# A selective-scan stage: one scan over both channel halves, the residual through TensorE, six of sixteen inflows on GpSimd

### What does this kernel compute?

```python
u, z = jnp.split(x @ in_w.T, 2, axis=-1)
u = silu(conv(u) + conv_b)
dbc = u @ xproj_w.T
dt = jax.nn.softplus(dbc[..., :dt_rank] @ dt_w.T + dt_b)
dA  = jnp.exp(dt[..., None] * A)
dBu = (dt * u)[..., None] * Bm[:, :, None, :]
h = dA_t * h + dBu_t                    # for every token, channel and state
y = einsum('bdn,bn->bd', h, C_t) + u * D
out = y * jax.nn.silu(z) @ out_w.T
...
return res + out_f + out_b              # x, forward, backward
```

### What was edited?

Each slot now spans two PSUM banks and holds the decays of both halves, so there are 2 slots of 1024 instead of 4 of 512, and one scan runs over the 1024 elements. The decay at the start of the second half is zero, and ScalarE adds the carried state of that half to the first inflow element by a small instruction of one column. The dt steps work on both halves at once and come one step later. The residual is added by TensorE as a product with the identity (doubled for the first of the two visits), and ScalarE copies the sum back. GpSimd makes six inflows, VectorE ten.

```diff
-BG = 4
-BY_G = (3, 5, 7, 9, 11, 13, 15)
+BG = 3
+BY_G = (1, 5, 7, 12, 14, 15)
-SLOTS = 4
+SLOTS = 2
...
-                pa = [bank(k, f"pa{i}") for i in range(SLOTS)]
+                pa = [bank(k, f"pa{i}", HF) for i in range(SLOTS)]
+                a0 = [sb(k, f"a0{i}", [P, NS]) for i in range(2)]
...
-                        order += [("decay", s, h) for h in range(HF)]
-                        if m + 1 < UNITS and n in (10, 11):
-                            order += [("square", m + 1, n - 10, h) for h in range(HF)]
-                        if m + 1 < UNITS and n == 12:
-                            order += [("relu", m + 1, h) for h in range(HF)]
+                        order.append(("decay", s))
+                        if m + 1 < UNITS and n in (11, 12):
+                            order.append(("square", m + 1, n - 11))
+                        if m + 1 < UNITS and n == 13:
+                            order.append(("relu", m + 1))
...
+                            pe.matmul(pq[:, kt * P:(kt + 1) * P], (ident if is_second(m) else ident2)[:, :],
+                                      bx[:, tiles_of_chunk(m).start + kt, :], start=True, stop=False)
                             for h in range(HF):
                                 i = pe.matmul(pq[:, kt * P:(kt + 1) * P], yz[:, h, kt * P:(kt + 1) * P],
-                                              wd[m % 2][:, W_O + h * D:W_O + (h + 1) * D], start=h == 0, stop=h == HF - 1)
+                                              wd[m % 2][:, W_O + h * D:W_O + (h + 1) * D], start=False, stop=h == HF - 1)
...
+                    def collect(m):
+                        act.wait_ge(s_op, m + 1)
+                        act.activation(flat(bx[:, tiles_of_chunk(m), :]), pq[:, :], ACT.Identity).then_inc(s_om, 1)
...
-                        for h in range(HF):
-                            i = turn["decay", s, h]
-                            if i >= SLOTS:
-                                act.wait_ge(s_taken, i - SLOTS + 1)
-                            act.activation(pa[i % SLOTS][:, :], dt[m % 2][:, h, :], ACT.Exp,
-                                           scale=wd[m % 2][:, W_A + h * NS + n:W_A + h * NS + n + 1]).then_inc(s_slot, 1)
+                        i = turn["decay", s]
+                        slot_free(i)
+                        rate = wd[m % 2][:, W_A:W_N]
+                        if after_other[i]:
+                            act.activation(pa[i % SLOTS][:, CH:CH + 1], zero[:, :], ACT.Identity)
+                        act.activation(pa[i % SLOTS][:, 0:CH], dt[m % 2][:, 0, :], ACT.Exp, scale=rate[:, n:n + 1])
+                        last = act.activation(pa[i % SLOTS][:, CH + 1:2 * CH], dt[m % 2][:, 1, 1:CH], ACT.Exp, scale=rate[:, NS + n:NS + n + 1])
+                        if not starts_scan(m):
...
+                            first = hh[s % HHS][:, 1, 0:1]
+                            last = act.activation(first, st[:, m % 2, n, 1:2], ACT.Identity, scale=a0[m % 2][:, n:n + 1], bias=first)
+                        last.then_inc(s_slot, 1)
...
-                        for h in halves:
-                            i = turn["decay", s, h]
-                            v.wait_ge(s_slot, i + 1)
-                            v.tensor_tensor_scan(hh[s % HHS][:, h, :], pa[i % SLOTS][:, :], hh[s % HHS][:, h, :],
-                                                 0.0 if first else st[:, m % 2, n, h:h + 1], ALU.mult, ALU.add).then_inc(s_taken, 1)
+                        i = turn["decay", s]
+                        v.wait_ge(s_slot, i + 1)
+                        v.tensor_tensor_scan(flat(hh[s % HHS][:, :, :]), pa[i % SLOTS][:, :], flat(hh[s % HHS][:, :, :]),
+                                             0.0 if starts_scan(m) else st[:, m % 2, n, 0:1], ALU.mult, ALU.add).then_inc(s_taken, 1)
```

More of the change, by code:

```diff
@@ L215, in layer0_mamba @@
                 sel = sb(k, "sel", [P, 2 * NS], BF16)
+                ident2 = sb(k, "ident2", [P, P])
+                zero = sb(k, "zero", [P, 1])
                 pre = sb(k, "pre", [P, 4, CH])
@@ L240, in load_vector @@
                     v.memset(eps[:, :], EPS).then_inc(s_eps, 1)
+                    v.memset(zero[:, :], 0.0)
                     v.memset(xt[:, :, 0:HALO], 0.0)
@@ L315, in layer0_mamba @@
                 pb = bank(k, "pb")
-                pa = [bank(k, f"pa{i}") for i in range(SLOTS)]
+                pa = [bank(k, f"pa{i}", HF) for i in range(SLOTS)]
+                a0 = [sb(k, f"a0{i}", [P, NS]) for i in range(2)]
                 pq = bank(k, "pq")
                 def handed():
-                    order = [("square", 0, f, h) for f in range(2) for h in range(HF)] + [("relu", 0, h) for h in range(HF)]
+                    order = [("square", 0, 0), ("square", 0, 1), ("relu", 0)]
                     for s in range(STEPS):
                         m, n = s // NS, s % NS
-                        order += [("decay", s, h) for h in range(HF)]
-                        if m + 1 < UNITS and n in (10, 11):
-                            order += [("square", m + 1, n - 10, h) for h in range(HF)]
-                        if m + 1 < UNITS and n == 12:
-                            order += [("relu", m + 1, h) for h in range(HF)]
+                        order.append(("decay", s))
[3 more added lines that the diff above has]
+                            order.append(("relu", m + 1))
                     return order
                 turn = {item: i for i, item in enumerate(handed())}
+                after_other = [item[0] == "decay" and (i < SLOTS or handed()[i - SLOTS][0] != "decay") for i, item in enumerate(handed())]
                 def dt_count(m):
-                    return turn["relu", m, HF - 1] + 1
+                    return turn["relu", m] + 1
                 def pre_count(k, j):
@@ L358, in is_second, with starts_scan, a0_count @@
                     return m // 2 % (NCH // B) >= NCH // B // 2
+                def starts_scan(m):
+                    return m // 2 % (NCH // B) == 0
+                def a0_count(m):
+                    return sum(not starts_scan(i) for i in range(m + 1))
                 def made(by, s):
@@ L401, in dt_project, with out_project @@
                                   start=True, stop=True).then_inc(s_din, 1)
[L403 to L412, removed]
+                    def out_project(m):
+                        pe.wait_ge(s_gate, m + 1)
+                        if m + 2 < UNITS:
+                            pe.wait_ge(s_ra, 2 * (m + 3))
+                        if m == UNITS - 2:
+                            pe.wait_ge(s_pre, pre_count(UNITS, 3))
+                        pe.wait_ge(s_om, m)
+                        for kt in range(4):
+                            pe.matmul(pq[:, kt * P:(kt + 1) * P], (ident if is_second(m) else ident2)[:, :],
+                                      bx[:, tiles_of_chunk(m).start + kt, :], start=True, stop=False)
                             for h in range(HF):
                                 i = pe.matmul(pq[:, kt * P:(kt + 1) * P], yz[:, h, kt * P:(kt + 1) * P],
-                                              wd[m % 2][:, W_O + h * D:W_O + (h + 1) * D], start=h == 0, stop=h == HF - 1)
-                        if of[-1] == 3:
-                            i.then_inc(s_op, 1)
+                                              wd[m % 2][:, W_O + h * D:W_O + (h + 1) * D], start=False, stop=h == HF - 1)
+                        i.then_inc(s_op, 1)
                     def prep(m, n):
@@ L425, in prep @@
                                 dt_project(m, n - 6)
-                        if m >= 2 and m - 2 < UNITS - 1 and n in (8, 9):
-                            out_project(m - 2, ((0, 1), (2, 3))[n - 8])
+                        if m >= 2 and n == 8:
+                            out_project(m - 2)
                         if m + 1 < UNITS:
@@ L460, in mamba_tensor @@
                         prep(0, n)
-                    spread_b(0)
-                    spread_b(1)
+                    for s in range(2):
+                        if s in BY_V:
+                            spread_b(s)
                     for s in range(STEPS):
@@ L522, in sigmoid, with z_squared, slot_free @@
                         act.activation(ab[:, :, :], ab[:, :, :], ACT.Sigmoid, scale=-1.0,
-                                       bias=keep[:, NCH + len(FACTORS):NCH + len(FACTORS) + 1]).then_inc(s_z2, 1)
-                        act.wait_ge(s_z2, m + 1)
+                                       bias=keep[:, NCH + len(FACTORS):NCH + len(FACTORS) + 1]).then_inc(s_zz, 1)
+                    def z_squared(m):
+                        act.wait_ge(s_zz, 2 * m + 1)
                         act.activation(ww[:, :, :], ab[:, :, :], ACT.Square).then_inc(s_zz, 1)
+                    def slot_free(i):
+                        if i >= SLOTS:
+                            act.wait_ge(s_taken, i - SLOTS + 1)
@@ L536, in relu_again @@
-                    def relu_again(m):
[L537 to L541, removed]
```

(114 more changed lines are left out.)

10 lines of the change are left out of this document (3 added, 7 removed).

### What did one profiled run look like?

How to read it: one execution, slowest core, us unless ns; L and a number is a source line. 1 busy time by engine, 2 the same in 40 slices (tenths; PEclk the granted TensorE clock), 3 DMA queues, 4 the chain that set the end, 5 groups by cost and what they waited for, 6 DMA issues and landing times.

```text
span 1604.2 us, 19704 instructions
## 1 busy us (share of the span) xinstructions
PE 1325.5 (83%) x6078; PEld 755.4 (47%) x6078; DVE 1250.6 (78%) x2004; ACT 968.3 (60%) x1797; POOL 1154.5 (72%) x677
## 2 busy tenths in 40 slices
PE   4578898888788888888888775898995999998994
PEld 3133333333333333333333332566995666665893
DVE  5299999999999999999999996433333776785875
ACT  4587777777777777777777653422553554552344
POOL 0199999999999999999999996340332544565473
PEclk9789999999999999999999998899997999997997
DMA  7223323223332323333232321330124200002043
GB/s 255 100 80 111 114 106 126 100 79 126 101 124 98 108 99 107 126 100 118 97 116 100 107 96 69 141 97 11 68 78 124 95 1 2 1 9 57 30 120 99
DMA packets 61240, 148.34 MB, mean 92 GB/s; under 512 B 7713, under 2 KB 32801, under 8 KB 51569
## 3 DMA queue, kind: packets, MB, share of 16 engines
q1 hardware_dynamic: 56368, 137.28, 25.0%
q0 software_dynamic: 4768, 9.81, 1.9%
HBM read 134.13 MB, written 18.56 MB: 95 GB/s over the span
## 4 chain that ended last, share of the span: by engine, by line
PE 31%; DVE 29%; ACT 18%; issue 14%; POOL 4%; DMA 1%; DVEq 0%; SPq 0%; POOLq 0%; ACTq 0%
DVE hh L659 14%; DVE hh L644 5%; ACT pa L578 4%; PE pq L375 4%; PE bank L1062 2%; PE bank L1058 2%; ACT L578 2%; PE bank L1072 2%; POOL hc L730 2%; PE bank L996 2%; PE py L454 2%; PE bank L986 2%; PE bank L987 2%; ACT uz L495 2%; PE pr L1494 1%
## 5 line engine op out<-in xcount | busy, mean ns | idle before, releaser
L730 POOL TENSOR_TENSOR hc<-hh,cs 128x1024 f32<-128x1024 f32 x256 | 599.1, 2359 | 26.6 <-DVE hh L659 22.5
L454 PE MATMUL py<-hc,ident 128*128 128x512 f32 x1024 | 490.6, 608 | 5.5 <-POOL hc L730 5.5
L659 DVE TENSOR_TENSOR_SCAN hh<-pa,st,hh 128x512 f32<-128x512 f32 x384 | 467.7, 1264 | 21.6 <-ACT pa L578 20.2
L578 ACT ACTIVATE pa<-dt,w 128x512 f32<-128x512 f32 x512 | 345.9, 685 | 225.8 <-DVE hh L659 224.7
L454 PEld LDWEIGHTS py<-hc,ident 128*128 128x128 f32 x1024 | 197.9, 196 | 221.5 <-issue 198.5
L720 POOL TENSOR_TENSOR hh<-dtu,bs 128x1024 f32<-128x1024 f32 x112 | 264.9, 2365 | 0.1
L644 DVE TENSOR_TENSOR hh<-dtu,pb 128x1024 f32<-128x1024 f32 x144 | 172.8, 1200 | 10.3 <-PE pb L441 8.6
L375 PE MATMUL pq<-xt,w 128*128 128x512 f32 x256 | 129.4, 632 | 45.7 <-ACT pre L487 20.2
L659 DVE TENSOR_TENSOR_SCAN hh<-pa,hh 128x512 f32<-128x512 f32 x128 | 148.0, 1203 | 8.4 <-ACT pa L578 8.3
L1183 POOL DMA_INDIRECT ytoken<-ysort,token x39 | 39.9, 1022 | 118.7 <-ACT ysort L1119 118.1
L375 PEld LDWEIGHTS pq<-xt,w 128*128 128x128 f32 x256 | 48.2, 198 | 121.5 <-issue 80.4
(11 more groups left out here) (268 smaller groups left out, 2492.9 us busy)
## 6 DMA issues: line engine op xcount, KB each, us to landing
cs<-bcrows SPq DMA_DIRECT2D x64, 1024.0 KB, 4.7
bs<-bcrows SPq DMA_DIRECT2D x16, 1024.0 KB, 5.7
bs<-bcrows SPq DMA_DIRECT2D x16, 768.0 KB, 6.4
rot<-in_rot SPq DMA_DIRECT2D x4, 1024.0 KB, 5.0
ysort<-ytoken SPq DMA_DIRECT2D x16, 256.0 KB, 4.5
wx<-in_l_w SPq DMA_DIRECT2D x4, 1024.0 KB, 10.2
wx<-in_l_w SPq DMA_DIRECT2D x1, 3072.0 KB, 11.4
xsorted<-in_pads SPq DMA_DIRECT2D x1, 2967.0 KB, 22.4
```

Of the source, the lines that this page charges most:

```text
L454: i = pe.matmul(py[:, h * CH:(h + 1) * CH], ident[:, :], hc[s % HCS][:, h, :], start=False, stop=n == NS - 1)
L578: act.activation(pa[i % SLOTS][:, :], dt[m % 2][:, h, :], ACT.Exp, scale=wd[m % 2][:, W_A + h * NS + n:W_A + h * NS + n + 1]).then_inc(s_s ...
L659: v.tensor_tensor_scan(hh[s % HHS][:, h, :], pa[i % SLOTS][:, :], hh[s % HHS][:, h, :], 0.0 if first else st[:, m % 2, n, h:h + 1], ALU.mu ...
L730: g.tensor_tensor(hc[s % HCS][:, :, :], hh[s % HHS][:, :, :], cs[j % 2][:, s % CG, :].unsqueeze(1).broadcast_to([P, HF, CH]), ALU.mult).th ...
```

### How fast was the old version?

| | |
|---|---|
| time, median of 3 (range) | 1606.32 us (1604.27 to 1610.1) |
| profiled execution | 1606.04 us, span 1604.2 us |
| busy: TensorE, VectorE | 1325.5 us, 1250.6 us |
| busy: ScalarE, GpSimd | 968.3 us, 1154.5 us |
| chain that ended last | PE 31%, DVE 29%, ACT 18%, issue 14%, POOL 4% |

### What was expected?

VectorE was taken to bound the scan stage: 53.8 us of work plus 3.2 us of waiting gives 57.0 us per unit, 0.7 us less, over 16 units 11 us, hence 1593 us, range 1574 to 1614.

### Did it help?

The edit cost 1.1% of the run time.

The changed kernel took 1624.9 us (median; 1618.57 to 1632.11) beside 1604.95 us for the kernel before in the same rounds: a ratio of 1.0113, 95% interval 1.0092 to 1.0134. It is slower by about 20 us where 1593 us had been forecast. The profiled execution took 1623.12 us, its span 1621.3 us.

What follows compares the result with a forecast made beforehand.

Steps and rivals of the forecast that it cites:

- VectorE, not GpSimd, sets the end.: Scan stage: GpSimd falls to 54.3 us per unit and no longer binds; VectorE, 53.8 us of work plus waiting, does.
- The work removed: VectorE's work per unit in the scan stage was to fall by about 1.6 us, to 53.8 us.
- The scan term: VectorE's scans: one of 1024 should save the second start, 0.12 us of 2.43 us, 1.9 us per unit.
- The starting point: Scan stage before the change: a unit lasts about 57.7 us, VectorE working about 55.4 and waiting about 2.3.
- The waiting: VectorE's waits in the scan stage, about 2.3 us per unit before, were taken as 3.2 us after the change.
- the two steps where the dt slots interleave: VectorE has only 1.2 us of other work while ScalarE makes decays, losing about 1 us at each step.
- that figure of the row: 0.48 us, taken as the delay between a scan's end and ScalarE's start on the next decays.
- The sigmoid's wait: The sigmoid with its table loads on ScalarE was still to cost about 1 us, though spread.
- TensorE's extra products for the residual: TensorE's four extra small products were expected to fit.
- The strongest way to the other side: ScalarE's longer queue meets halved slots at table loads: VectorE waits 6 us per unit, about 1640 us; slower by over 0.5%: 0.19.
- The forecast time: Whole kernel: 1593 us, range 1574 to 1614; chance of faster by over 0.5% 0.56, within 0.5% 0.25.

### Why was the prediction wrong?

**The main cause.** Two parts of the change, where the six inflows were put and the residual's way through TensorE and ScalarE, made VectorE wait longer than its saved work was worth. Moving the six inflows alone to states 1, 3, 5, 7, 9, 11 left 1625.2 us, the residual alone back on VectorE left 1622.9 us, both together gave 1592.2 us, where the changed kernel took 1624.9 us and the kernel before 1604.95 us. Both edits together cut VectorE's waits from 160 to 900 us from 54.8 to 22.6 us.

The traces show how. From step 8 of each unit (a unit has 16 steps, one per state) to its dt times u, two paths of about 24 us run side by side, and VectorE waits for the later one. One goes through ScalarE: its copy of the residual waited 0.88 us for TensorE and took 0.60 us ahead of the sigmoid and its two table loads, so scan 11 waited 1.96 us. The other is GpSimd's: it idled up to 1.02 us before each product of steps 6 to 8 and then had ten products in a row, those of states 12, 14 and 15 and dt times u among them. In the changed kernel's usual unit the first was the later one: GpSimd's ninth product waited 1.10 us for scan 13. With the residual back alone the second was: the ten products ran without a gap, and VectorE waited 1.99 us for dt times u.

That these two parts hold the loss is shown; how the second path came to be as long as the first is in part open. With the residual back alone TensorE's granted clock fell to 0.55 for a few steps and GpSimd's run began 1.2 us late behind it, so that by my estimate only 0.8 of the 1.99 us was GpSimd's own. And the new placement moves VectorE's inflows too, into gaps where it had waited 0.63 us for ScalarE.

**"VectorE, not GpSimd, sets the end."** Half right. By its sum GpSimd no longer binds: busy 97.7% of the 15 units before, 91.7% after. But the queues are in order and the buffers a few steps deep, so each engine can be the slower one in its own stretch of a unit, and the stretches add up. Before, GpSimd had an inflow every second step and ran almost without a gap; after, it idled in the first part of a unit and was nearly as late as ScalarE in the second. A sum per unit could not see that; where in the unit each product falls does.

**The work removed.** A fall of 1.6 us per unit was forecast; VectorE's busy time fell from 803.81 to 791.19 us over 15 units, 0.84 us each. The scan term was too large: two scans took 2.43 us, the fused one takes 2.34, 0.09 us less and not 0.12 us, over 16 steps 1.4 us and not 1.9. The starting point was too high as well: a unit lasted 56.19 us and not 57.7, which had been worked out from GpSimd's mean durations although its records overlap a little (4.67 us for two of 2.36) and the first units of a sequence are shorter.

**The waiting.** This is the step that failed most: of the 1.86 us per unit between the forecast (0.7 us less) and the measurement (1.16 us more), 1.1 us is waiting and the rest work. Waiting was to grow from 2.3 to 3.2 us per unit; VectorE's idle time grew from 2.60 to 4.60 us (39.0 and 69.0 us over 15 units). In the unit shown the waits for ScalarE add up to the 3.2 us, but not for the reasons given. Those at the two steps where the dt slots interleave were forecast at about 1 us each and were 0.63: the forecast put 0.48 us between the end of a scan and ScalarE's start, but that figure of the row is how long ScalarE had idled, and in the changed kernel the exponential starts 0.03 us after the scan (820.44 after 820.41 us). The sigmoid's wait was forecast at 1 us and was 1.96 in the unit shown, since the copy of the residual, counted only as work taken from VectorE, was put just ahead of it in ScalarE's queue. Two waits were not seen at all: that for dt times u, 0.67 us per unit, and that for TensorE's spread of B, 6.9 us in all. TensorE's extra products for the residual did not simply fit, as the forecast had it: the copy waited for TensorE. So 0.84 us less work met 2.00 us more waiting: 1.16 us per unit, 17.4 us over 15.

**The strongest way to the other side** named ScalarE's queue and the halved slots, at 1640 us. The queue was part of it; the slots were not shown to be. With four half-step slots and two scans per step the kernel took 1646 us, but seven units in which VectorE waited for TensorE at a lower clock account for that; the four units without that wait took 57.6 to 57.7 us, beside 57.7 to 57.95 in the changed kernel.

**The forecast time** was reachable, though not with the residual on TensorE: with the fused scan and six inflows kept, the inflows at other states and the residual back on VectorE, the kernel took 1592.2 us, 12.7 us less than the kernel before. That it is close to the forecast 1593 us is chance, since VectorE there does the 0.66 us per unit that the forecast had taken away. VectorE's sum of work was not the obstacle.

### What carries over to other kernels?

Where two nearly full engines pass work to each other through a few buffers, compare their work stretch by stretch and not by the unit: moving an operation off the fuller engine brings nothing if the rest of its work is then bunched. When one edit takes a named wait away and the time stays, look at which wait grew by as much; two paths of nearly equal length show themselves only when both are shortened at once. Look first, though, whether a third engine has slowed down in the edited kernel: here TensorE's granted clock moved with edits that did not aim at it, and units in which it fell and others in which it did not tell more than the total. And an operation that leaves a busy engine should be costed where it lands: what it waits for there, and what stands behind it in that queue.

### What did the runs show of the hardware?

- **A scan of twice the length cost nearly twice as much.** From zero state a scan of 512 elements took 1203 ns and one of 1024 took 2282 ns, 1079 ns more; reading the first state from memory added about 61 ns to each. The Trainium skill, "DVE: opcode table, instruction layouts, handler registers and perf-mode slots", section "Datapath and trigger behaviour", says that this scan runs at half throughput; the trace agrees, with 2282 ns for 1024 elements beside 1201 ns for VectorE's inflow, a plain product, over as many. That the start is small leaves little for a fused scan to save.
- **A one-column instruction is not free.** ScalarE's instruction of 128x1 with scale and bias read from memory took 375 ns, 192 times, 71.9 us in all; the exponential of 512 columns that stands shortly ahead of it took 688.
- **A table load cost 1.28 us and no more.** It stood 0.01 us behind the copy that ended at 808.07 us, and the sigmoid started 0.02 us behind it. The Trainium skill, "ScalarE: Activation LUTs", section "What ACT_TABLE_LOAD costs", gives 1283 ns for the load, which agrees, and about 1380 ns of drain with every switch, which this trace does not show.
- **Less work on one engine went with a lower clock of another.** With the small ScalarE instruction gone, TensorE's mean granted clock over 160 to 900 us was 0.93, beside 0.98 in the changed kernel. In the stretch at 0.54 in the window shown, four of TensorE's matmuls took 3.62 us, which took 1.88 at the full 2.4 GHz, and for a few steps TensorE was the engine that VectorE waited for. What makes the clock fall in one unit and not in another is not shown: ahead of that stretch TensorE was busy 6.90 of 9.20 us, and in the changed kernel's unit from 787 us it was busy 6.97 of 9.20 us (790.0 to 799.2 us) and kept a clock of 1.00 through the next 10.1 us.
